# Attention's groups that are normalised by DMA: reciprocals, factors, multiplication and stores moved to earlier units; feed forward's roots put between its row additions

## The chip, the cores and the metric

One Trainium2 chip, all eight cores. Each core computes two of the sixteen batch entries and nothing is exchanged between cores. The metric is the device time in microseconds (us) of the slowest core; the profile shows one execution, on its slowest core, core 0.

## The reference, cut to what matters

Two layers of "cross attention, then feed forward", each added to the residual x. The change touches the second layer only:

```
q, k, v = Wq z + bq, Wk c + bk, Wv c + bv      # z = layernorm(x), c = the context; 16 heads of 16
amap    = softmax(mask * (q.k)/4 - (1-mask) * 1e6) * mask
x       = x + tanh(g) * (amap v)
x4      = layernorm(x) as 4 experts' rows; gate, up = x4 @ gate_up_proj
x       = x + tanh(g) * ((silu(gate) * up) @ down_proj)
```

Everything is float32. The softmax's denominator is a sum over 512 positions and the division is made after the product with v.

## The kernel before, in words

The first layer (a long convolution and a mixture of experts) fills the first 240 us. Then `attention_phase` and `ffn_phase` run as one block, each engine with an instruction list of its own, in an order written out by hand. An engine, and SyncE's queue too, does its list strictly in order: a wait at its head holds back all that stands behind it.

**Units and groups.** Attention has 32 (batch entry, head) pairs in 16 units of two heads (UNITS). A unit is eight steps, i = 0 to 7. TensorE's loop makes, in round u, the eight score products of unit u (L1437, tile psS, three buffers), and, two units behind, e = u - 2, the eight transposed score products of unit e (L1448, psB), after which ScalarE takes the exponentials (L1368). VectorE takes one maximum for every psS (L1507), eight for a unit; TensorE goes on with psS only when VectorE has freed one. The maxima of unit u are turned by TensorE in round u + 1, step 2, copied by ScalarE (L1325) and laid out by GpSimd's `diagonals(u)` (L1258), which therefore runs in round u + 1. SyncE's loop counts in e: its steps i = 0 and i = 4 wait for TensorE's b_ok of unit e, that is, for round e + 2, and issue there the fills of later units (`fill`, L1141) and one or two loads of feed forward's weights or rows (`load`, L1166 to L1174).

Two units make a group of four heads, and there are eight groups. The values va have a column of ones, so that the product psO (L1388) holds each head's output and its denominator; ScalarE copies it to osb (`output(g)`, L1331, in round 2g + 6, step 1). The last three groups are turned and divided on VectorE (`divided`). The first five (BY_DMA) go down a ladder over four queues:

1. `denominators(g)`, SyncE L1181: osb to den, 8 KB in pieces of 64 bytes. At the end of e = 2g + 4.
2. `invert(g)`, VectorE L1491 and L1493: waits for that transfer, reciprocal times mask. In unit 2g + 8, step 2; the fifth after all units.
3. `factors(g)`, SyncE L1188: waits for invert, writes 8 KB to DRAM. At the end of e = 2g + 6.
4. `repeated(g)`, SyncE L1194: waits for the factors' landing and for the multiplication of group g - 1 (y_ok), reads the factors back as 256 KB, repeated over 32 partitions. In e = 2g + 8, step 0.
5. `outputs(g)`, GpSimd L1267: waits for that transfer, osb *= rec. In GpSimd's u = 2g + 10 ahead of a weight split, the last two after all units.
6. `store(g)`, SyncE L1201: waits for the multiplication, four transfers of 32 KB into xa. At the end of e = 2g + 9, the fifth after all.

GpSimd also splits feed forward's first weights into a high and a low part (`split`, L1274 and L1276): gate and up in u = 8 to 11, down in u = 12 to 15.

**Feed forward** begins with GpSimd adding the stored groups to the rows x (L1587, four pieces; needs all stores landed), VectorE adding the turned groups (L1745), statistics, and GpSimd's roots (L1590, one for each piece), then the normalised rows are turned and multiplied on TensorE.

Of the kernel before, what the change touches and what calls it, by code (L numbers as in the profile page):

```python
# [44 lines left out]
UNITS = BC * AH // 2  # L45
# [8 lines left out]
FE = 4  # L54
# [1007 lines left out]
def attention_phase(nc, sem, s, d, m, lay, rows2, out):  # L1062
# [10 lines left out]
    BY_DMA = GROUPS - 3  # L1073
# [9 lines left out]
    with ExitStack() as both:  # L1083
# [49 lines left out]
        def fill(eng, u):  # L1133

            b, pair = divmod(u, AH // 2)
            j, within = divmod(pair, AH // 2 // KC)
            if within == 0:
                eng.wait_ge(s["lay_out"][b, 0, j], 16 * 3)
                eng.wait_ge(s["lay_out"][b, 1, j], 16 * 3)
            for n in range(2):  # L1140
                eng.dma_start(operand(u, n, slice(0, 2)).bitcast(F32),  # L1141
                              bass.AP(tensor=lay.tensor, offset=(b * 2 * QROWS * AH + 2 * pair + n) * L,
                                      ap=[[AH * L, QROWS], [QROWS * AH * L, 2], [1, L]])).then_inc(fill_in[u % SLOTS], 16)

        @block.sync
        def _(sp):
# [59 lines left out]
            for e in range(UNITS):  # L1206
                for i in (0, 4):
                    if i == 4 and e == 1:
                        spill_second(1)
                    if i == 0 and 1 <= e < UNITS - SLOTS + 1:  # L1210
                        sp.wait_ge(b_ok, 8 * e)
                        fill(sp, e - 1 + SLOTS)
                    for _ in range(0 if e < 2 else 2 if i == 4 and e < 6 else 1):
                        if n == FE + 6 * LB:
                            break
                        if n == 0:
                            for j in range(KC):
                                sp.wait_ge(s["lay_out"][1, 0, j], 16 * 3)
                        sp.wait_ge(b_ok, 8 * e + i + 1)
                        load(n)  # L1220
                        n += 1
                    if i == 0 and e % 2 == 0 and 4 <= e // 2 < BY_DMA + 4:
                        repeated(e // 2 - 4)
                if e % 2 == 0 and 2 <= e // 2 < BY_DMA + 2:
                    denominators(e // 2 - 2)
                if e % 2 == 0 and 3 <= e // 2 < BY_DMA + 3:
                    factors(e // 2 - 3)
                if e % 2 == 1 and 4 <= e // 2 < BY_DMA + 4:
                    store(e // 2 - 4)
            repeated(BY_DMA - 1)  # L1230
            store(BY_DMA - 1)
            ffn["sync"](sp)

        @block.gpsimd
        def _(pool):
# [57 lines left out]
            for u in range(2, UNITS):  # L1293
                diagonals(u)
                if u == 2:
                    pool.memset(yT[:, 0], 0.0).then_inc(yT0_ok, 1)
                    pool.memset(yT[:, 1:, 0:BY_DMA % TURNED], 0.0).then_inc(yT0_ok, 1)
                if u >= 10 and u % 2 == 0:
                    outputs((u - 10) // 2)
                if 8 <= u < 8 + LB:  # L1300
                    split("gu", u - 8)
                if 12 <= u < 12 + LB:
                    split("dn", u - 12)
            for g in range((UNITS - 10) // 2, BY_DMA):
                outputs(g)
            ffn["gpsimd"](pool)

# [163 lines left out]
        def _(dve):  # L1471
# [23 lines left out]
            for u in range(UNITS):  # L1495
                if u == 1:
                    dve.wait_ge(mc_in, 16)
                    dve.tensor_scalar(mcg[:], mcol[:], th[:, 2:3], None, ALU.mult).then_inc(mcg_ok, 1)
                for i in range(8):
                    k, j = divmod(i, 2)  # L1500
                    n = 8 * u + i
                    if i == 2 and u >= 8 and u % 2 == 0:
                        invert((u - 8) // 2)
                    dve.wait_ge(s_ok, n + 1)
                    if u >= 2:
                        dve.wait_ge(mt_ok, u - 1)
                    dve.tensor_reduce(nmax[:, u % 2, j * P // 2 + k:j * P // 2 + k + 1], psS[n % 3][:], AX.X, ALU.max, negate=True).then_inc(max_ok, 1)  # L1507
# [9 lines left out]
                dve.wait_ge(rmT_ok, n)  # L1517
                dve.tensor_tensor(yT[:, 1:, g % TURNED], turned[:, :, :, 0:HD], rmT[:].unsqueeze(3).broadcast_to((P, LB, GH, HD)), ALU.mult).then_inc(yT_ok, 1)

            invert(BY_DMA - 1)  # L1520
            divided(GROUPS - 3)
            ffn["second_gates"](dve, (0, 1))
            divided(GROUPS - 2)
# [5 lines left out]
def ffn_phase(nc, sem, s, d, m, f, out, ctx):  # L1529
# [52 lines left out]
    def gpsimd(pool):  # L1582
        pool.wait_ge(f["x_in"], 16 * FE)
        f["rows_there"](pool)
        rows = slice(0, f["by_dma"])
        for e in range(FE):
            pool.tensor_tensor(x[rows, e, :], x[rows, e, :], xa[rows, e, :], ALU.add).then_inc(x0_ok, 1)  # L1587
        for e in range(FE):
            pool.wait_ge(vare_ok, e + 1)
            pool.tensor_tensor(rstd[:, e:e + 1], vare[:, e:e + 1], mhalf[:, e:e + 1], ALU.pow).then_inc(rstd_ok, 1)  # L1590
        for e in range(1, FE):
            for k in range(LB):
                pool.wait_ge(dnhi_ok, LB * e + k + 1)
                pool.tensor_tensor(part("dn_lo", e)[:, k, :], raw("dn", e)[:, k, :], part("dn_hi", e)[:, k, :], ALU.subtract).then_inc(dnlo_ok, 1)  # L1594
# [278 lines left out]
```

## Time and profile before

| | us |
|---|---|
| median of 3 runs | 423.89 (422.20 to 425.43) |
| profiled execution: its time | 422.84 |
| its span on core 0, the slowest | 421.1 (other cores 414.2 to 420.1) |
| row additions on GpSimd, core 0 | 364.77 to 369.69 |
| last instruction | 421.1 |

Times in the rows are us from the span's start. PE is TensorE, PEld its weight loads, DVE VectorE, ACT ScalarE, POOL GpSimd, SP or SPq SyncE with its queue. A duration on SPq is that of issuing, not of the transfer. In brackets stands the idle time of the engine before the row, and what ended it. Timeline rows merge equal neighbours (x4).

### The profile page before, as it was taken

The numbers are of one execution on the slowest core, as the hardware profiler recorded it, in microseconds if no ns is written. First come the engines' busy times: TensorE is split into PE (matmuls) and PEld (weight loads), VectorE is DVE, ScalarE is ACT, GpSimd is POOL, SyncE is SP. The second block draws the span as 40 slices with busy tenths as digits, with TensorE's granted clock in tenths as the row PEclk, the third lists the DMA queues.
The fourth block names the chain that finished last, engine by engine and source line by source line (L and its number), as shares of the span: only waits on it lengthen the run. The fifth ranks groups of instructions, "written<-read, shape, count | busy, mean of one in ns | idle before, by whom it ended". The sixth has DMA issues, their size and how long they took to land. (4 is left out here: it accounts for less than half of the span.)

```text
span 421.1 us, 5653 instructions; the slowest of 8 cores (414.2 to 421.1 us)
## 1 busy us (share of the span) xinstructions
PE 365.1 (87%) x1842; PEld 256.5 (61%) x1842; DVE 265.5 (63%) x472; ACT 176.8 (42%) x324; POOL 186.6 (44%) x191
## 2 busy tenths in 40 slices
PE   0889998989899999999997599899998997269796
PEld 0779897868788888889895444333333322147584
DVE  3477678777435471745263357788989948268472
ACT  1351220554224332413032226788777777026070
POOL 2557857439003130312031536523689771427631
PEclk9999999999999999999999655599999999759899
DMA  6699994053955668320106702979964431455041
GB/s 141 156 232 277 257 250 119 2 193 93 358 121 135 169 152 253 126 76 0 40 11 201 177 11 76 231 207 268 242 183 97 111 105 44 101 213 199 0 151 50
DMA packets 28449, 61.38 MB, mean 146 GB/s; under 512 B 5238, under 2 KB 5366, under 8 KB 27648
## 3 DMA queue, kind: packets, MB, share of 16 engines
q1 hardware_dynamic: 26260, 56.07, 47.8%
q10 hardware_dynamic: 2160, 4.96, 4.2%
q8 instruction: 15, 0.25, 0.2%
q14 instruction: 14, 0.11, 0.1%
HBM read 51.76 MB, written 9.61 MB: 146 GB/s over the span
## 5 line engine op out<-in xcount | busy, mean ns | idle before, releaser
L1507 DVE TENSOR_REDUCE att_nmax<-att_psS 128x1 f32<-128x512 f32 x128 | 79.9, 683 | 21.5 <-PE att_psS L1437 21.5
L1368 ACT ACTIVATE att_pt<-att_psB 128x512 f32<-128x512 f32 x128 | 70.1, 601 | 22.5 <-PE att_psB L1448 14.3
L1437 PE MATMUL att_psS<-att_qk 56*128 56x512 f32 x128 | 57.5, 538 | 10.3 <-DMA att_qk<-att_lay 5.5
L1448 PE MATMUL att_psB<-att_qk 56*128 56x512 f32 x128 | 54.9, 507 | 2.0 <-ACT att_pt L1368 2.0
L1437 PEld LDWEIGHTS att_psS<-att_qk 56*128 56x128 f32 x128 | 24.4, 214 | 50.8 <-DVE att_nmax L1507 29.8
L764 POOL TENSOR_TENSOR moe_hid<-moe_hid,cwb 128x512 f32<-128x512 f32 (+1 forms) x15 | 19.5, 1305 | 79.8 <-DVE moe_hid L1030 56.0
L412 PE MATMUL mix_psY<-mix_kv,mix_skew 128*128 128x288 f32 (+3 forms) x256 | 46.8, 340 | 2.7 <-POOL mix_kv L264 1.3
L412 PEld LDWEIGHTS mix_psY<-mix_kv,mix_skew 128*128 128x128 f32 x256 | 42.6, 200 | 7.7 <-POOL mix_kv L264 1.7
L1258 POOL TENSOR_TENSOR att_qk<-att_mrow,ident 4x512 fp32r<-4x512 f32 x32 | 33.0, 1031 | 31.7 <-ACT att_mrow L1325 30.4
L1030 DVE TENSOR_TENSOR moe_hid<-moe_psU,moe_act_g 128x512 f32<-128x512 f32 (+1 forms) x18 | 10.7, 600 | 35.5 <-issue 19.7
L831 ACT ACTIVATE moe_act_g<-moe_psG 128x512 f32<-128x512 f32 (+1 forms) x18 | 9.4, 525 | 56.1 <-PE moe_psG L858 56.1
L1388 PE MATMUL att_psO<-att_pt,att_va 128*32 128x512 f32 x224 | 30.2, 614 | 0.9 <-ACT att_pt L1368 0.5
L1448 PEld LDWEIGHTS att_psB<-att_qk 56*128 56x128 f32 x128 | 23.2, 201 | 10.5 <-issue 5.8
L299 POOL TENSOR_TENSOR mix_zq<-mix_zs 128x176 f32<-128x176 f32 x32 | 18.2, 573 | 16.4 <-DVE mix_zs L554 16.1
L1594 POOL TENSOR_TENSOR ffn_dn_lo<-ffn_dn_raw,ffn_dn_hi 128x512 fp32r<-128x512 f32 x12 | 19.3, 1645 | 10.7 <-ACT ffn_dn_hi L1614 10.7
L541 DVE TENSOR_TENSOR mix_z<-mix_psY,mix_qq 128x256 f32<-128x256 f32 x32 | 13.5, 423 | 15.5 <-PE mix_psY L412 14.1
L856 PE MATMUL moe_psD<-moe_dn_hi,moe_h_hi 128*128 128x512 f32 x48 | 19.0, 395 | 0.0
L857 PE MATMUL moe_psD<-moe_dn_lo,moe_h_hi 128*128 128x512 f32 x48 | 18.9, 395 | 0.0
L858 PE MATMUL moe_psD<-moe_dn_hi,moe_h_lo 128*128 128x512 f32 x48 | 18.9, 394 | 0.0
L1731 DVE TENSOR_TENSOR ffn_gu_lo<-ffn_gu_raw,ffn_gu_hi 128x1024 fp32r<-128x1024 f32 x12 | 17.5, 1488 | 0.4 <-ACT ffn_gu_hi L1601 0.3
L554 DVE TENSOR_TENSOR mix_zs<-mix_psW,mix_z 128x352 f32<-128x352 f32 x32 | 16.4, 514 | 0.0
L856 PE MATMUL moe_psU<-zhi,gu_hi 128*128 128x512 f32 (+1 forms) x48 | 16.3, 339 | 0.0
(314 smaller groups left out, 861.5 us busy)
## 6 DMA issues: line engine op xcount, KB each, us to landing
mix_skew<-taps_pad SPq DMA_DIRECT2D x28, 256.0 KB, 10.3
att_qk<-att_lay SPq DMA_DIRECT2D x32, 224.0 KB
gu_raw<-in_moe_gu SPq DMA_DIRECT2D x4, 1536.0 KB, 9.0
ffn_gu_raw<-in_ffn_gu SPq DMA_DIRECT2D x16, 256.0 KB, 6.7
ffn_gu_raw<-in_ffn_gu SPq DMA_DIRECT2D x8, 512.0 KB, 6.4
moe_dn_raw<-in_moe_dn SPq DMA_DIRECT2D x4, 768.0 KB, 8.9
att_lay<-moe_k_hi SPq DMA_DIRECT2D x12, 256.0 KB, 7.6
cwb<-cw_rows SPq DMA_DIRECT2D x12, 256.0 KB
```

Of the source, the lines that this page charges most:

```text
L412: mm = pe.matmul(psY[h % 3][:, lag * PAIRS:LB * PAIRS], skew[:, h % SKEWS, lag * P:(lag + 1) * P], kv[:, g % 2, h % QUAD, 0:LB - lag, :].r ...
L764: pool.tensor_tensor(hid[:, j % 2, part], hid[:, j % 2, part], cwb[:, u % 2, c, cols], ALU.mult).then_inc(hid2_ok, 1)
L856: pe.matmul(o, w_hi, x_hi, start=first, stop=False)
L857: pe.matmul(o, w_hi, x_lo, start=False, stop=False)
L858: return pe.matmul(o, w_lo, x_hi, start=False, stop=last)
L1258: pool.tensor_tensor(maxrow(u, j).rearrange("p (k c) -> p k c", k=LB), mrow[rows, u % 2, :].unsqueeze(1).broadcast_to((MAXROWS, LB, P)), i ...
L1368: act.activation(pt[:, e % PTS, k, 1 - j, :], psB[(8 * e + i) % 3][:], ACT.Exp).then_inc(exp_ok, 1)
L1388: mm = pe.matmul(psOut(g)[2 * HD * h:2 * HD * (h + 1), :], va[:, b, k, h0 + h, :], pt[:, (2 * g + h // 2) % PTS, k, h % 2, :], start=(k == ...
L1437: pe.matmul(psS[n % 3][:], operand(u, j, 0)[:, cols], operand(u, j, 1), start=True, stop=True).then_inc(s_ok, 1)
L1448: pe.matmul(psB[n % 3][:], operand(e, 1 - j, 1)[:, cols], operand(e, 1 - j, 0), start=True, stop=True).then_inc(b_ok, 1)
L1507: dve.tensor_reduce(nmax[:, u % 2, j * P // 2 + k:j * P // 2 + k + 1], psS[n % 3][:], AX.X, ALU.max, negate=True).then_inc(max_ok, 1)
L1594: pool.tensor_tensor(part("dn_lo", e)[:, k, :], raw("dn", e)[:, k, :], part("dn_hi", e)[:, k, :], ALU.subtract).then_inc(dnlo_ok, 1)
```

## The change

Pair and unit numbers as above; nothing of what is computed changes, and no instruction is added or removed.

- `invert(g)`: from unit 2g + 8, step 2, to unit 2g + 7, step 4; all five are now in the loop.
- `factors(g)`: from the end of e = 2g + 6 to the end of e = 2g + 5.
- `repeated(g)`: from e = 2g + 8, step 0, behind its load, to e = 2g + 6, step 4, ahead of its loads.
- `outputs(g)`: from GpSimd's u = 2g + 10, ahead of the split, to u = 2g + 9, behind the split; the fifth stays after the loop.
- `store(g)`: from the end of e = 2g + 9 to the end of e = 2g + 7, behind `factors(g + 1)`.
- Feed forward's roots: root e comes after row addition e + 1 and no longer after all four.

```diff
--- before.py
+++ after.py
@@ -1210,6 +1210,8 @@
                     if i == 0 and 1 <= e < UNITS - SLOTS + 1:
                         sp.wait_ge(b_ok, 8 * e)
                         fill(sp, e - 1 + SLOTS)
+                    if i == 4 and e % 2 == 0 and 3 <= e // 2 < BY_DMA + 3:
+                        repeated(e // 2 - 3)
                     for _ in range(0 if e < 2 else 2 if i == 4 and e < 6 else 1):
                         if n == FE + 6 * LB:
                             break
@@ -1219,16 +1221,12 @@
                         sp.wait_ge(b_ok, 8 * e + i + 1)
                         load(n)
                         n += 1
-                    if i == 0 and e % 2 == 0 and 4 <= e // 2 < BY_DMA + 4:
-                        repeated(e // 2 - 4)
                 if e % 2 == 0 and 2 <= e // 2 < BY_DMA + 2:
                     denominators(e // 2 - 2)
-                if e % 2 == 0 and 3 <= e // 2 < BY_DMA + 3:
-                    factors(e // 2 - 3)
-                if e % 2 == 1 and 4 <= e // 2 < BY_DMA + 4:
-                    store(e // 2 - 4)
-            repeated(BY_DMA - 1)
-            store(BY_DMA - 1)
+                if e % 2 == 1 and 2 <= e // 2 < BY_DMA + 2:
+                    factors(e // 2 - 2)
+                if e % 2 == 1 and 3 <= e // 2 < BY_DMA + 3:
+                    store(e // 2 - 3)
             ffn["sync"](sp)
 
         @block.gpsimd
@@ -1295,13 +1293,13 @@
                 if u == 2:
                     pool.memset(yT[:, 0], 0.0).then_inc(yT0_ok, 1)
                     pool.memset(yT[:, 1:, 0:BY_DMA % TURNED], 0.0).then_inc(yT0_ok, 1)
-                if u >= 10 and u % 2 == 0:
-                    outputs((u - 10) // 2)
                 if 8 <= u < 8 + LB:
                     split("gu", u - 8)
                 if 12 <= u < 12 + LB:
                     split("dn", u - 12)
-            for g in range((UNITS - 10) // 2, BY_DMA):
+                if u >= 9 and u % 2 == 1:
+                    outputs((u - 9) // 2)
+            for g in range((UNITS - 8) // 2, BY_DMA):
                 outputs(g)
             ffn["gpsimd"](pool)
 
@@ -1499,8 +1497,8 @@
                 for i in range(8):
                     k, j = divmod(i, 2)
                     n = 8 * u + i
-                    if i == 2 and u >= 8 and u % 2 == 0:
-                        invert((u - 8) // 2)
+                    if i == 4 and 7 <= u < 7 + 2 * BY_DMA and u % 2 == 1:
+                        invert((u - 7) // 2)
                     dve.wait_ge(s_ok, n + 1)
                     if u >= 2:
                         dve.wait_ge(mt_ok, u - 1)
@@ -1517,7 +1515,6 @@
                 dve.wait_ge(rmT_ok, n)
                 dve.tensor_tensor(yT[:, 1:, g % TURNED], turned[:, :, :, 0:HD], rmT[:].unsqueeze(3).broadcast_to((P, LB, GH, HD)), ALU.mult).then_inc(yT_ok, 1)
 
-            invert(BY_DMA - 1)
             divided(GROUPS - 3)
             ffn["second_gates"](dve, (0, 1))
             divided(GROUPS - 2)
@@ -1583,11 +1580,12 @@
         pool.wait_ge(f["x_in"], 16 * FE)
         f["rows_there"](pool)
         rows = slice(0, f["by_dma"])
-        for e in range(FE):
-            pool.tensor_tensor(x[rows, e, :], x[rows, e, :], xa[rows, e, :], ALU.add).then_inc(x0_ok, 1)
-        for e in range(FE):
-            pool.wait_ge(vare_ok, e + 1)
-            pool.tensor_tensor(rstd[:, e:e + 1], vare[:, e:e + 1], mhalf[:, e:e + 1], ALU.pow).then_inc(rstd_ok, 1)
+        for e in range(FE + 1):
+            if e < FE:
+                pool.tensor_tensor(x[rows, e, :], x[rows, e, :], xa[rows, e, :], ALU.add).then_inc(x0_ok, 1)
+            if e > 0:
+                pool.wait_ge(vare_ok, e)
+                pool.tensor_tensor(rstd[:, e - 1:e], vare[:, e - 1:e], mhalf[:, e - 1:e], ALU.pow).then_inc(rstd_ok, 1)
         for e in range(1, FE):
             for k in range(LB):
                 pool.wait_ge(dnhi_ok, LB * e + k + 1)
```

## Rows read from the trace of the kernel before

**Rows 1.** The page of the profile: its head, and the chain's shares by engine.
```profile
span 421.1 us, 5653 instructions; the slowest of 8 cores (414.2 to 421.1 us)
...
PE 23%; DMA 10%; DVE 4%; POOL 3%; SPq 2%; issue 2%; ACT 1%; DVEq 0%; POOLq 0%; ACTq 0%
```

**Rows 2.** The chain of waits: start us, us, engine, tile and line.
```profile
285.45 9.06 DMA att_den<-att_osb
...
353.63 4.73 DMA att_rec<-att_rec_rows
358.50 1.29 POOL att_osb L1267
...
361.82 2.79 DMA ffn_xa<-att_osb
364.77 4.92 POOL ffn_x L1587 x4
369.69 0.53 POOL ffn_rstd L1590
```

**Rows 3.** SyncE's queue in order of time: start us, us of issuing, line, transfer.
```profile
302.83 0.78 SPq L1141 DMA_DIRECT2D att_qk<-att_lay  x2
...
315.84 2.77 SPq L1201 DMA_DIRECT2D ffn_xa<-att_osb  x4
318.65 0.44 SPq L1174 DMA_DIRECT2D ffn_dn_raw<-in_ffn_dn  x1
319.19 0.57 SPq L1194 DMA_DIRECT2D att_rec<-att_rec_rows  x1
319.80 0.47 SPq L1174 DMA_DIRECT2D ffn_dn_raw<-in_ffn_dn  x1
320.37 0.57 SPq L1181 DMA_DIRECT2D att_den<-att_osb  x1
```

**Rows 4.** VectorE in order of time: units 7, 9, 11, 13, 15; reciprocals; a variance.
```profile
289.95 2.48 DVE L1507 TENSOR_REDUCE att_nmax<-att_psS 128x1 f32<-128x512 f32 x4 [0.22 <-PE att_psS L1437]
...
294.54 0.25 DVE L1491 RECIPROCAL att_rden<-att_den 128x16 f32<-128x16 f32 x1 [0.59 <-DMA att_den<-att_osb]
...
301.52 2.48 DVE L1507 TENSOR_REDUCE att_nmax<-att_psS 128x1 f32<-128x512 f32 x4 [0.22 <-PE att_psS L1437]
...
313.02 2.48 DVE L1507 TENSOR_REDUCE att_nmax<-att_psS 128x1 f32<-128x512 f32 x4 [0.21 <-PE att_psS L1437]
...
317.21 2.07 DVE L1493 TENSOR_TENSOR att_rden<-att_rden,att_mden 128x16 f32<-128x16 f32 x1
...
325.79 2.48 DVE L1507 TENSOR_REDUCE att_nmax<-att_psS 128x1 f32<-128x512 f32 x4 [0.22 <-PE att_psS L1437]
...
337.59 2.48 DVE L1507 TENSOR_REDUCE att_nmax<-att_psS 128x1 f32<-128x512 f32 x4 [0.22 <-PE att_psS L1437]
...
367.73 0.15 DVE L1753 TENSOR_SCALAR ffn_vare<-ffn_mv 128x1 f32<-128x1 f32 x1
```

**Rows 5.** GpSimd in order of time: casts and subtractions of the weight splits.
```profile
308.86 1.04 POOL L1274 CAST ffn_gu_hi<-ffn_gu_raw 128x1024 fp32r<-128x1024 f32 x1
309.98 2.38 POOL L1276 TENSOR_TENSOR ffn_gu_lo<-ffn_gu_raw,ffn_gu_hi 128x1024 fp32r<-128x1024 f32 x1
...
316.87 2.38 POOL L1276 TENSOR_TENSOR ffn_gu_lo<-ffn_gu_raw,ffn_gu_hi 128x1024 fp32r<-128x1024 f32 x1
...
333.22 0.61 POOL L1274 CAST ffn_dn_hi<-ffn_dn_raw 128x512 fp32r<-128x512 f32 x1
333.91 1.28 POOL L1276 TENSOR_TENSOR ffn_dn_lo<-ffn_dn_raw,ffn_dn_hi 128x512 fp32r<-128x512 f32 x1
```

**Rows 6.** The tile att_rec_rows: us from a factor store's issue to its landing.
```profile
DMA to landing us min/median/max: 4.3/6.3/7.7
```

**Rows 7.** TensorE in order of time: the first turning back.
```profile
358.28 0.72 PE L1412 MATMUL att_psB<-ident,att_yT 128*128 128x128 f32 x4 [1.11 <-DVE att_yT L1518]
```

**Rows 8.** Stretches of core 0: us, busy (x count) by engine, clock, DMA share, GB/s.
```profile
370.00:380.00 10.00, 7.75 (x27) 6.04 (x28) 7.46 (x14) 3.82 (x6) 1.31 (x3) 0.62 0.38 160
```

## The prediction

> **What bounds the kernel now.** I read the page first, then the chain of waits, then the queues of SyncE, VectorE and GpSimd in order of time. The span is 421.1 us, and on the chain TensorE has 23% and DMA 10% [rows 1]: the end is set by handovers as much as by products. The chain's late part is the ladder of the five groups that go by DMA. The fifth group's factors are fetched from 353.63 in 4.73 us, multiplied at 358.50, stored, the last store lands 2.79 us after its issue, and only at 364.77 do the row additions start [rows 2]. TensorE had turned the other groups back by 359.0 [rows 7]. So some 7 us at the end belong to the ladder. Ahead of that, the reader is to see how tightly VectorE's reductions follow each other, with 0.2 us between fours [rows 4]: attention has no slack in which VectorE could wait unpunished.
>
> **The change, part by part.** I call the start of unit 2g + 7's fifth reduction (step 4) the place of group g, for that is where its reciprocal goes. The places are 289.95, 301.52, 313.02, 325.79 and 337.59 [rows 4], 11.5, 12.8 and 11.8 us apart from the second on. Whatever delays a place delays all of attention, since psS has three buffers and TensorE's list is in order.
>
> *Group 0.* Its denominators are issued at 285.45 and land 9.06 us later, at 294.51 [rows 2]; VectorE waited for them even at the old, later position, its reciprocal standing at 294.54 [rows 4]. The new place is 289.95: a stall of 4.6 us.
>
> *Group 1.* The factors of group 0 now go out at about 295.1; such a store lands after 4.3 to 7.7, median 6.3 us [rows 6], so at 301.4. `repeated(0)` waits for that in e = 6, ahead of a load and of `denominators(1)`: with 0.57 and 0.47 us for them [rows 3], these are issued at 302.5. For the latency of 8 KB in a full queue I take 5.3, midway between the 4.3 and the 6.3 of rows 6; the ends are 2.79 and 9.06 [rows 2]. The reciprocal is at 307.8, 6.3 us behind its place (group 0's stall included).
>
> *Groups 2 to 4: the circle.* Here the change costs most. `store(g - 1)` now stands on SyncE at the end of e = 2g + 5, where TensorE is in round 2g + 7, but the multiplication it waits for is in GpSimd's u = 2g + 7, which runs in round 2g + 8, behind `diagonals` and behind the weight split. SyncE stands until then. Behind the store wait the four stores, in e = 8 a fill, a load, `repeated(g)`, a load, and `denominators(g + 1)`, for which VectorE stands at the place of g + 1. (`repeated(g)` waits for the same multiplication.) From one place to the next:
> - place to the end of GpSimd's split: 309.98 + 2.38 - 301.52 = 10.84 us [rows 4, 5];
> - multiplication 1.29 [rows 2];
> - stores, load, repetition, load up to the issue of the denominators: 320.37 - 315.84 = 4.53; a fill in e = 8 adds 0.78 [rows 3];
> - their landing: behind a repetition that was issued 1.18 us earlier [rows 3] and takes 4.73 even in an empty queue [rows 2], so not under 3.5; I take the 4.3 of rows 6, the same 8 KB in a light queue, as SyncE has been silent for some 10 us. Ends 2.79 and 9.06.
>
> That makes 21.7 us to group 2 and 21.0 to group 3. For group 4 the split is that of the down weights, 1.97 instead of 3.50 us [rows 5]: 19.4. Against 11.5, 12.8 and 11.8 this is 10.2 + 8.2 + 7.6 = 26.0 us. Group 4's place comes at 337.59 + 6.3 + 26.0 = 369.9.
>
> *The tail.* From there: 9.3 to the end of the last split, 1.29 multiplication, 2.77 for four stores [rows 3], `repeated(4)` from issue to multiplication 358.50 - 353.63 = 4.87, and multiplication to row additions 364.77 - 358.50 = 6.27 [rows 2]: 24.5, so 394.4 against 364.77, +29.6 us. Before, this stretch was 27.2; 2.7 us is what the earlier ladder gives. TensorE's turning back is over 21.4 us after the place (359.0 - 337.59 [rows 7, 4]) and is not what ends last.
>
> *The roots.* The first root waited for all four additions, until 369.69 [rows 2]; its variance was there at 367.88 [rows 4]. In between the additions it starts then, and addition 3, 0.6 us late, is not needed before the next piece's statistics are done: -1.7.
>
> *The clock.* TensorE stands some 8 us at each of three stalls; after the 10.4 us before feed forward it was granted 0.62 in 370 to 380, thus partly 1.2 GHz [rows 8]. Of the 10.84, what lies ahead of the split is 7.3 us; TensorE has only a part of it and VectorE's four ready reductions another. Each stall can cost 0 to 7.3 more; I take 0.3 each, 1 in all, for those reductions and handovers carry most of it.
>
> VectorE's second instruction of a reciprocal took 2.07 us at 317.21, to 319.28; GpSimd's subtraction, begun at 316.87, ended at 319.25 [rows 4, 5]. By the Trainium skill (SBUF — State Buffer, Who interferes with whom) a VectorE instruction with two inputs in SBUF and a GpSimd one that reads it exclude each other for a whole instruction. The trace agrees. By that rule the new place, away from the 2.38 us subtractions, would save up to 1.9 us in group 2; I count nothing, since the place now follows a stall.
>
> The Trainium skill (SBUF — State Buffer, The DMA setup-cost knee) gives every transfer a fixed cost of roughly 2 us. With 2.0 for the three landings, an estimate from that page, the sum would be 6.9 us lower, 444.8; the rows have 4.3 at least for this size [rows 6].
>
> **Sum.** +29.6 - 1.7 + 1.0 = +28.9 on the profiled execution's 422.84 makes 451.7. The median, 423.89, is 1.05 above that execution; I predict 452 for the runs.
>
> **Rivals.**
> - *Faster: the ladder moves up and the new waits are harmless* (SyncE late, nobody needs it). Turning back at 359.0 would bound; VectorE's first row addition at 359.1 instead of 366.0, and 1.7 from the roots: 414.2. For it: the ladder does end last now. Against it: a queue in strict order with the denominators behind the store. It decides if denominators land within about 5 us of an issue that no store delays. 4%.
> - *No change: only the reciprocals stall, the stores don't block.* +6.3, nothing for groups 2 to 4, -8.6 at the end: 420.5, up to 425 with a later stall of 2 us each. 4%.
> - *Slower, but by one circle:* the store blocks once, +6.3 + 10.2, then SyncE's catching up absorbs it, and -5 at the end: about 434. Against: the wait is tied to the previous place, so it comes again each pair. 7%.
> - *Slower still: the clock.* The row of the 10.4 us wait shows 0.62 behind it [rows 8]. If every stall is followed by 1.2 GHz that TensorE can't hide, 5 us for each of three: 467. The Trainium skill (TensorE: Matmul & The Clock Gate, HAM oscillation) describes this, every burst behind a wait beginning at half clock. 5%.
>
> My forecast has 80%. The range 437 to 464 goes from landings of 2.8 us (-4.5) with a milder first stall, and nearly down to the one-circle case, to landings of 6.3 (+6) with a clock cost of 5. Below 1% a measurement of this kernel can't tell a change from none. Faster 4%, same 4%, slower 92%.
>
> **What would show it.** VectorE idle before the reciprocals by some 5, 2, 10, 8 and 8 us, released by att_den; SyncE's stores waiting 8 to 10 us for GpSimd's multiplication, each `denominators` directly behind them; places some 20 us apart from the third on; row additions near 394; first root before the third addition. Wrong would be: denominators of groups 2 to 4 issued before the multiplication, or VectorE's gaps under 3 us.

## The result and the profile after

The changed kernel takes 470.53 us (median of 4, 468.83 to 473.50), the kernel before 423.94 beside it: 1.111 times as long, interval 1.104 to 1.118. Slower was forecast, by 28; it is slower by 47, beyond the range's upper end of 464. The direction and the mechanism held, the size did not. Some executions of every kernel are a few per cent longer, with a lower clock on one half of the chip; medians are over all executions, ratios and intervals over the others, so the two differ a little.

The page of the changed kernel, whose slowest core is now core 5: the head, the chain's shares by tile and line (where the profiled execution ends last), and the group of the reciprocals with the idle time of VectorE before them.

```profile
span 467.1 us, 5656 instructions; the slowest of 8 cores (456.9 to 467.1 us)
...
DMA att_den<-att_osb 7%; PE att_psS L1435 6%; PE att_psO L1386 5%; DMA att_qk<-att_lay 3%; SPq L1201 2%; DVE att_nmax L1505 2%; PE att_psB L1446 1%; POOL att_qk L1256 1%; POOL att_osb L1265 1%; DMA att_rec<-att_rec_rows 1%; PE ffn_psD L1655 1%; PE ffn_psG L1655 1%; PE ffn_psD L1657 1%; PE ffn_psD L1656 1%; DVE ffn_gu_lo L1729 1%
...
L1489 DVE RECIPROCAL att_rden<-att_den 128x16 f32<-128x16 f32 x5 | 1.3, 251 | 39.6 <-DMA att_den<-att_osb 39.6
```

Before, no group of reciprocals stood among the costly ones; now VectorE waits 39.6 us in all for the denominators, and 7% of the span is the landing of att_den on the chain. VectorE in order of time shows where. These answer to the places of [rows 4].

```profile
293.90 0.25 DVE L1489 RECIPROCAL att_rden<-att_den 128x16 f32<-128x16 f32 x1 [6.37 <-DMA att_den<-att_osb]
...
308.54 0.24 DVE L1489 RECIPROCAL att_rden<-att_den 128x16 f32<-128x16 f32 x1
308.82 0.90 DVE L1491 TENSOR_TENSOR att_rden<-att_rden,att_mden 128x16 f32<-128x16 f32 x1
...
334.71 0.25 DVE L1489 RECIPROCAL att_rden<-att_den 128x16 f32<-128x16 f32 x1 [13.78 <-DMA att_den<-att_osb]
...
360.04 0.25 DVE L1489 RECIPROCAL att_rden<-att_den 128x16 f32<-128x16 f32 x1 [10.60 <-DMA att_den<-att_osb]
...
383.37 0.25 DVE L1489 RECIPROCAL att_rden<-att_den 128x16 f32<-128x16 f32 x1 [8.82 <-DMA att_den<-att_osb]
```

The waits are 6.4 us in group 0 (1.4 to 3.7 on the other seven cores), none in group 1, then 13.8, 10.6 and 8.8. The reciprocals, which stood some 11 to 13 us apart, are now 26.2, 25.3 and 23.3 us apart from group 1 on. SyncE's queue around group 2, the same transfers as in [rows 3]:

```profile
309.75 0.33 SPq L1188 DMA_DIRECT2D att_rec_rows<-att_rden  x1
321.75 2.79 SPq L1201 DMA_DIRECT2D ffn_xa<-att_osb  x4
324.58 0.95 SPq L1141 DMA_DIRECT2D att_qk<-att_lay  x2
325.58 0.42 SPq L1171 DMA_DIRECT2D ffn_gu_raw<-in_ffn_gu  x1
326.10 0.57 SPq L1194 DMA_DIRECT2D att_rec<-att_rec_rows  x1
326.71 0.50 SPq L1171 DMA_DIRECT2D ffn_gu_raw<-in_ffn_gu  x1
327.31 0.57 SPq L1181 DMA_DIRECT2D att_den<-att_osb  x1
```

The factors of group 1 go out at 309.75; the next thing is `store(0)`, 12.0 us later. Behind its four transfers come the fill, a load, the repetition, a load, and only then, at 327.31, the denominators that VectorE has been waiting for since 320.9. GpSimd shows what the store waited for [rows 5]:

```profile
307.55 2.14 POOL L1256 TENSOR_TENSOR att_qk<-att_mrow,ident 4x512 fp32r<-4x512 f32 x2 [4.78 <-ACT att_mrow L1323]
...
318.10 2.39 POOL L1274 TENSOR_TENSOR ffn_gu_lo<-ffn_gu_raw,ffn_gu_hi 128x1024 fp32r<-128x1024 f32 x1
320.44 1.29 POOL L1265 TENSOR_TENSOR att_osb<-att_osb,att_rec 128x512 f32<-128x512 f32 x1
...
341.38 2.14 POOL L1256 TENSOR_TENSOR att_qk<-att_mrow,ident 4x512 fp32r<-4x512 f32 x2 [14.04 <-ACT att_mrow L1323]
...
347.03 1.30 POOL L1265 TENSOR_TENSOR att_osb<-att_osb,att_rec 128x512 f32<-128x512 f32 x1
...
395.50 1.28 POOL L1265 TENSOR_TENSOR att_osb<-att_osb,att_rec 128x512 f32<-128x512 f32 x1
...
411.67 2.48 POOL L1585 TENSOR_TENSOR ffn_x<-ffn_x,ffn_xa 80x512 f32<-80x512 f32 x2 [4.97 <-DMA ffn_xa<-att_osb]
```

Diagonals, the weight split to 320.49, the multiplication of group 0, and 0.02 us after its end the store. The last row is the row additions: 411.67 against 364.77 [rows 2]; on the eight cores they start at 402.3 to 411.7, and at 358.8 to 364.8 before. SyncE's waits (line waited for: us in total, times, longest) between 290 and 412:

```profile
SPq L1201 <- POOL att_osb L1265: 54.9, 5, 12.8
```

These were 20.1 us, the longest 5.7, before. And the stretches of core 5 (columns as in [rows 8]) show a second price:

```profile
319.00:335.00 16.00, 2.56 (x18) 0.83 (x16) 2.18 (x6) 2.77 (x7) 8.12 (x6) 0.67 0.42 119
335.00:341.00 6.00, 5.17 (x19) 1.90 (x19) 3.85 (x7) 2.39 (x5) 0.00 (x0) 0.50 0.02 4
```

TensorE is busy 2.6 of 16 us, and in the 6 us behind the wait it is granted 0.50, that is 1.2 GHz, while being busy 5.2 of them. What that costs is measured further down.

### The profile page after: what moved, and what is told of

Read it like the earlier page. It is cut to its first block, busy times and chain, and to the rows that moved or that the text cites. A ratio compares the mean times of both kernels' runs of the same rounds, so it can differ in the third digit from the quotient of the medians.

```text
span 467.1 us, 5656 instructions; the slowest of 8 cores (456.9 to 467.1 us)
## 1 busy us (share of the span) xinstructions
PE 378.0 (81%) x1842; PEld 259.4 (56%) x1842; DVE 264.8 (57%) x472; ACT 176.8 (38%) x324; POOL 187.3 (40%) x191
## 4 chain that ended last, share of the span: by engine, by line
PE 23%; DMA 11%; DVE 4%; POOL 4%; SPq 4%; issue 3%; ACT 1%; POOLq 0%; DVEq 0%; ACTq 0%
DMA att_den<-att_osb 7%; PE att_psS L1435 6%; PE att_psO L1386 5%; DMA att_qk<-att_lay 3%; SPq L1201 2%; DVE att_nmax L1505 2%; PE att_psB L1446 1%; POOL att_qk L1256 1%; POOL att_osb L1265 1%; DMA att_rec<-att_rec_rows 1%; PE ffn_psD L1655 1%; PE ffn_psG L1655 1%; PE ffn_psD L1657 1%; PE ffn_psD L1656 1%; DVE ffn_gu_lo L1729 1%
## 5 line engine op out<-in xcount | busy, mean ns | idle before, releaser
L1435 PE MATMUL att_psS<-att_qk 56*128 56x512 f32 x128 | 61.4, 574 | 47.7 <-DVE att_nmax L1505 45.0
L1435 PEld LDWEIGHTS att_psS<-att_qk 56*128 56x128 f32 x128 | 26.4, 233 | 93.1 <-DVE att_nmax L1505 74.4
L1446 PE MATMUL att_psB<-att_qk 56*128 56x512 f32 x128 | 60.4, 560 | 1.0 <-ACT att_pt L1366 0.9
L1386 PE MATMUL att_psO<-att_pt,att_va 128*32 128x512 f32 x224 | 36.6, 734 | 0.7 <-ACT att_pt L1366 0.5
L1446 PEld LDWEIGHTS att_psB<-att_qk 56*128 56x128 f32 x128 | 25.5, 225 | 11.3 <-issue 6.1
L1489 DVE RECIPROCAL att_rden<-att_den 128x16 f32<-128x16 f32 x5 | 1.3, 251 | 39.6 <-DMA att_den<-att_osb 39.6
L1592 POOL TENSOR_TENSOR ffn_dn_lo<-ffn_dn_raw,ffn_dn_hi 128x512 fp32r<-128x512 f32 x12 | 19.3, 1645 | 10.6 <-ACT ffn_dn_hi L1612 10.6
```

What stands on the lines that cost most here:

```text
L1386: mm = pe.matmul(psOut(g)[2 * HD * h:2 * HD * (h + 1), :], va[:, b, k, h0 + h, :], pt[:, (2 * g + h // 2) % PTS, k, h % 2, :], start=(k == ...
L1435: pe.matmul(psS[n % 3][:], operand(u, j, 0)[:, cols], operand(u, j, 1), start=True, stop=True).then_inc(s_ok, 1)
L1446: pe.matmul(psB[n % 3][:], operand(e, 1 - j, 1)[:, cols], operand(e, 1 - j, 0), start=True, stop=True).then_inc(b_ok, 1)
```

## The experiments

Ratios are to runs of the kernel before on the same chip; these had medians of 430.4 us (beside the kernels with denominators ahead, denominators from ScalarE, multiplication ahead and 50 extra products), 427.3 (stores back, reciprocals alone, roots alone, the version meant to beat both) and 425.4 (74, 58 and 48 extra products and the two reordered ends). The changed kernel itself was not run again beside them. Where two of my kernels are compared I use the trace, above all the time from group 1's reciprocal to the row additions, called the stretch: 308.54 to 411.67, 103.1 us, in the changed kernel (101.9 to 103.4 on its eight cores, mean 102.6).

**Denominators ahead in SyncE's list**

```diff
+                if e % 2 == 0 and 2 <= e // 2 < BY_DMA + 2:
+                    denominators(e // 2 - 2)
                 for i in (0, 4):
 ...
-                if e % 2 == 0 and 2 <= e // 2 < BY_DMA + 2:
-                    denominators(e // 2 - 2)
```

> The changed kernel, but SyncE issues denominators(g) at the start of e = 2g + 4, ahead of that unit's fill, loads and repetition, instead of at its end. They still stand behind the store of group g - 2 and its wait. Theory (circle of waits; the landing is long because of the transfers issued just ahead of it): from one place to the next 2.7, 1.8 and 1.7 us of issuing fall away, and the landing, 7.4, 7.2 and 6.7 us in the changed kernel, comes down to about 4; group 0's stall shrinks by some 4 us too. Sum about -19: 451. Rival (8 KB in 64-byte pieces need their 7 us whatever is ahead): only the issuing falls away, about 464 with unchanged landings of 7 us. Rival (the store's wait is not what holds): no change.

Measured: 447.67, ratio 1.033 (1.022 to 1.044), where the changed kernel has 1.111. SyncE's queue, then VectorE:

```profile
323.26 2.77 SPq L1201 DMA_DIRECT2D ffn_xa<-att_osb  x4
326.13 0.57 SPq L1181 DMA_DIRECT2D att_den<-att_osb  x1
```

```profile
328.37 0.25 DVE L1489 RECIPROCAL att_rden<-att_den 128x16 f32<-128x16 f32 x1 [5.93 <-DMA att_den<-att_osb]
```

Denominators directly behind the store reach VectorE 2.24 us after their issue, against 7.4 in the changed kernel. So the rival that 64-byte pieces need their 7 us is out. The trace's DMA records say the same: in the changed kernel the pieces of group 2 begin to move only at 332.9, 5.6 us after their issue, and have moved by 334.2. The landing is long through what is issued just ahead, 0.8 to 1.2 MB of loads, repetition and, in group 2 alone, a fill. It does not follow the bytes in proportion: the fill's 0.46 MB make 7.4 out of 7.2. The stretch is 81.5 to 82.2 us on all eight cores (303.4 to 385.3 on core 5), 21 shorter, and seven cores do not wait for group 0's denominators at all. The gain is larger than expected, since I had taken a landing of 4.

**Denominators from ScalarE's queue**

```diff
-                if e % 2 == 0 and 2 <= e // 2 < BY_DMA + 2:
-                    denominators(e // 2 - 2)
 ...
                 act.activation(osb[:, g % OUTS, :], psOut(g)[:], ACT.Copy).then_inc(osb_ok, 1)
+                if g < BY_DMA:
+                    act.wait_ge(osb_ok, g + 1)
+                    if g > 0:
+                        act.wait_ge(rden_ok, g)
+                    act.dma_start(den[:], osb[HD:P:2 * HD, g % OUTS, :]).then_inc(den_in, 16)
```

> The changed kernel, but the denominators are issued from ScalarE's queue right behind the copy of the output, so that they no longer stand behind SyncE's wait for the multiplication. SyncE's order is otherwise that of the changed kernel, its waits of some 10 us for the multiplication included. Theory (the loss is the denominators' place behind that wait): VectorE no longer waits for groups 2 to 4, the circle is open and the earlier ladder shows at the end: 415 to 425, about 418. Rival (the wait on SyncE itself costs, by late repetitions, loads and stores): 440 or more, with GpSimd or TensorE waiting for transfers.

Measured: 437.86, ratio 1.019 (1.013 to 1.025). In its profile VectorE waits for denominators once, 2.0 us, in group 0; SyncE still stands 12.4 us for the multiplication (311.5 to 323.9). With that wait left in place and the denominators taken from behind it, over four fifths of the loss is gone. Neither number was quite right: 438 lies between theory and rival. A part of what stays is the rival's: from VectorE's waits between 285 and 390,

```profile
DVE att_rden L1492 <- DMA att_rec_rows<-att_rden: 2.7, 1, 2.7
```

`invert(g)` waits not only for its denominators, the one wait that the ladder names, but also for the landing of the factors of group g - 1, which are read out of the tile that it overwrites. The factors of group 2 now go out at 330.60, behind all that SyncE had held back, and VectorE waits 2.7 us for them in group 3 (2.5 to 2.9 on all eight cores). Another part is taken apart below, with the version meant to beat both.

**Multiplication ahead of the split**

```diff
+                if u >= 9 and u % 2 == 1:
+                    outputs((u - 9) // 2)
                 if 8 <= u < 8 + LB:
                     split("gu", u - 8)
 ...
-                if u >= 9 and u % 2 == 1:
-                    outputs((u - 9) // 2)
```

> The changed kernel, but GpSimd multiplies ahead of the weight split of that unit, not behind it. Theory (circle from place to place): the split, 3.5, 3.5 and 2.0 us, and 2.0 at the tail, falls out of the way from place to store: -11, about 459, and TensorE's cold stretches stay. Rival (VectorE's waits are bound by the landing, which starts from something other than the multiplication): no change, 470.

Measured: 464.96, ratio 1.077 (1.067 to 1.086). On core 0 the stretch is 302.2 to 393.7, 91.5 us, 11.6 less (90.5 to 93.0 on the eight cores): the split's 11 us were in the circle.

**Stores back at their old position**

```diff
-                if e % 2 == 1 and 3 <= e // 2 < BY_DMA + 3:
-                    store(e // 2 - 3)
+                if e % 2 == 1 and 4 <= e // 2 < BY_DMA + 4:
+                    store(e // 2 - 4)
+            store(BY_DMA - 1)
```

> The changed kernel with the stores back at the end of e = 2g + 9. repeated(g) stays in e = 2g + 6, step 4, ahead of the denominators, and waits for the same multiplication of group g - 1. Theory (two waits on one event): SyncE is held by the repetition instead, the circle stays closed; only the four stores' issue, 2.7 us, and the fill and one load ahead of the repetition leave it, and the landing has less ahead of it: -3.5 to -5 for each of three, less at the tail: about 458. Rival (the store's wait alone is the fault): 425.

Measured: 454.61, ratio 1.066 (1.058 to 1.074). SyncE's waits between 290 and 392:

```profile
SPq L1193 <- POOL att_osb L1266: 34.7, 4, 9.8
```

L1193 is the repetition, which in the changed kernel had no wait for GpSimd left, because the store had taken it. The circle stays closed with the store out of it; two waits hang on one event, and undoing one only moves the loss to the other. On core 0 the stretch is 312.0 to 396.7, 84.7 us, 18 less, more than expected: with four stores, a load and a fill fewer ahead the landing also comes down, to 5.2 to 5.5.

**Reciprocals alone, in the kernel before**

```diff
-                    if i == 2 and u >= 8 and u % 2 == 0:
-                        invert((u - 8) // 2)
+                    if i == 4 and 7 <= u < 7 + 2 * BY_DMA and u % 2 == 1:
+                        invert((u - 7) // 2)
 ...
-            invert(BY_DMA - 1)
```

> The kernel before, with only the reciprocals moved half a pair earlier, to unit 2g + 7, step 4; SyncE's and GpSimd's orders are those of before. Theory: VectorE stalls where the denominators have not landed: 4.6 us in group 0 and, with the queue drained by that, 0 to 1 us in each later group; the factors still go out at their old position, so little is won: +5 to +8, about 430. Rival (the stall alone makes the loss of the changed kernel): 460 or more. Rival (slack swallows it): 424.

Measured: 440.64, ratio 1.037 (1.028 to 1.046), by which it is +15.6 us: twice what I expected. Group 0 is as foreseen (VectorE waits 4.5 us on its core 6), but the later groups lose too. SyncE's queue there, then VectorE:

```profile
342.75 2.67 SPq L1201 DMA_DIRECT2D ffn_xa<-att_osb  x4
...
346.35 0.57 SPq L1194 DMA_DIRECT2D att_rec<-att_rec_rows  x1
...
347.88 0.58 SPq L1181 DMA_DIRECT2D att_den<-att_osb  x1
348.55 0.83 SPq L1188 DMA_DIRECT2D att_rec_rows<-att_rden  x1
```

```profile
354.61 0.25 DVE L1491 RECIPROCAL att_rden<-att_den 128x16 f32<-128x16 f32 x1 [1.99 <-DMA att_rec_rows<-att_rden]
```

The last denominators are issued at 347.88, behind the store of group 2 and a repetition, but the profile has another transfer land last: the factors of group 3, still at their old place behind the denominators (348.55), whose tile the reciprocal overwrites. VectorE waits 1.99 us for them, and 1.06 and 1.12 in the two groups before. The reciprocal cannot move alone: the transfers around it were placed for the old date. With group 0's 4.5 these waits are 8.7 us on that core; the rest of the 15.6 was not taken apart.

**TensorE kept busy in the waits**

```diff
+                        if u in (11, 13, 15) and i == 7:
+                            for _ in range(50):
+                                pe.matmul(psM[:, P:], operand(u, j, 0)[:, cols], operand(u, j, 1)[:, P:], start=True, stop=True)
```

> The changed kernel with 50 extra products of 384 columns (into unused columns of psM, never read) in units 11, 13 and 15, where TensorE stands waiting for VectorE; they are done before the wait ends. It adds work and takes nothing away. Theory (part of what the prediction missed is the clock: in the changed kernel the stretch behind each wait is granted 0.50, and from the place to the diagonals it takes 6.7 us where before it took 5.1): granted clock 1.0 behind the waits, 1.5 us less in each of three circles and 2 at the tail, about 464. Rival (that part is handovers, not the clock): 470 or a little more.

> The changed kernel again with extra products of 384 columns while TensorE waits, now 74, 58 and 48 of them (units 11, 13, 15) at 0.177 us each, so that they fill the waits of 14.3, 11 and 9 us but for about 1 us. With 50 the stretch behind the first two waits was still granted 0.50 and behind the third 1.0, where the multiplication came 10.7 us after the reciprocal, against 12.1 in the changed kernel. Theory (a wait costs a second time, through the clock behind it): granted clock near 1.0 behind all three, multiplication 10.7 to 11 us behind the reciprocal in each, units 12 and 14 back at 6.2 from 7.7 us: 4 to 6 us less than the changed kernel. Rival (the clock falls again soon whatever TensorE did): as the changed kernel.

Measured: 470.93, ratio 1.096 (1.090 to 1.103) with 50; 471.49, ratio 1.106 (1.099 to 1.112) with 74, 58 and 48. The whole times hardly tell; the trace of the first kernel does. Core 7, columns as in [rows 8], then VectorE's reciprocals and GpSimd's multiplications:

```profile
342.00:348.00 6.00, 6.00 (x25) 1.61 (x18) 2.73 (x5) 3.73 (x8) 1.95 (x2) 0.50 0.00 0
...
366.00:372.00 6.00, 5.43 (x35) 2.11 (x35) 4.96 (x9) 5.73 (x12) 2.98 (x4) 1.00 0.00 0
...
390.00:396.00 6.00, 5.85 (x25) 1.39 (x21) 0.00 (x0) 3.91 (x8) 1.45 (x2) 0.50 0.00 1
```

```profile
339.29 0.25 DVE L1492 RECIPROCAL att_rden<-att_den 128x16 f32<-128x16 f32 x1 [15.11 <-DMA att_den<-att_osb]
...
363.29 0.25 DVE L1492 RECIPROCAL att_rden<-att_den 128x16 f32<-128x16 f32 x1 [9.31 <-DMA att_den<-att_osb]
...
386.46 0.25 DVE L1492 RECIPROCAL att_rden<-att_den 128x16 f32<-128x16 f32 x1 [11.51 <-DMA att_den<-att_osb]
```

```profile
351.62 1.28 POOL L1265 TENSOR_TENSOR att_osb<-att_osb,att_rec 128x512 f32<-128x512 f32 x1
...
372.93 1.28 POOL L1265 TENSOR_TENSOR att_osb<-att_osb,att_rec 128x512 f32<-128x512 f32 x1
...
398.59 1.28 POOL L1265 TENSOR_TENSOR att_osb<-att_osb,att_rec 128x512 f32<-128x512 f32 x1
```

Behind the second wait TensorE kept 1.00 (the stretch 366 to 372), and from reciprocal to multiplication it took 9.64 us; the changed kernel at half clock took 10.81 there (360.04 to 370.85), with the same split. Behind the first and third the clock fell: 12.33 and 12.13, as in the changed kernel. On core 2 of the same kernel it was the last wait behind which the clock stayed (1.00 from 382 to 388): 9.71 us instead of 12.13. (On core 5 it stayed there too, but the extra products ran 1.1 us longer into the way behind the reciprocal, and it took 10.74.) In the kernel with 74, 58 and 48, core 4 kept the clock behind the first wait (11.18 us against 12.32) and lost it behind the second (10.81, as unchanged); behind the third it kept it at first (0.87 from 384 to 390, then 0.57) and took 10.99. So the price of half clock is shown: 1.2 us from reciprocal to multiplication behind each of the first two long waits, and 2.4 behind the last.

What it gives in all is less than the 4 to 6 us expected. The stretch, as the mean of eight cores, is 102.6 us in the changed kernel, 101.6 with 50 products and 100.6 with 74, 58 and 48. The whole times do not settle it: neither median is below the changed kernel's 470.53, while the first kernel's ratio is (1.090 to 1.103 against 1.104 to 1.118), each measured beside other runs of the kernel before. And the clock was not to be had behind every wait: with 74, 58 and 48 each core kept 1.00 in the microseconds behind one of its three, and which one differed from core to core.

**The roots alone, in the kernel before** (the diff is the second half of the change)

> The kernel before, with only the roots put between the row additions. Theory: the first root starts at its variance, 367.9 instead of 369.65, and all behind it moves by 1.7: 422.2. Rival (feed forward's start is hidden behind the weights' splits): no change, 423.9.

Measured: 427.06 beside 427.25, ratio 1.002 (0.997 to 1.006): nothing. GpSimd, VectorE and TensorE of core 0:

```profile
366.36 2.48 POOL L1588 TENSOR_TENSOR ffn_x<-ffn_x,ffn_xa 80x512 f32<-80x512 f32 x2 [5.00 <-DMA ffn_xa<-att_osb]
369.56 0.56 POOL L1591 TENSOR_TENSOR ffn_rstd<-ffn_vare,mhalf 128x1 f32<-128x1 f32 x1 [0.72 <-DVE ffn_vare L1754]
370.08 1.26 POOL L1588 TENSOR_TENSOR ffn_x<-ffn_x,ffn_xa 80x512 f32<-80x512 f32 x1
```

```profile
370.24 1.39 DVE L1758 TENSOR_SCALAR ffn_xa<-ffn_x,ffn_mv,ffn_rstd 128x512 f32<-128x512 f32 x1
```

```profile
371.68 1.11 PE L1665 MATMUL ffn_psT<-ident,ffn_xa 128*128 128x128 f32 x4 [8.29 <-DVE ffn_xa L1758]
...
379.07 0.63 PE L1660 MATMUL ffn_psG<-ffn_gu_hi,ffn_zlo 128*128 128x512 f32 x1
...
380.20 0.48 PE L1658 MATMUL ffn_psU<-ffn_gu_hi,ffn_zhi 128*128 128x512 f32 x1
```

The first root does start early, 3.2 us behind the additions' start and not 4.9. But the normalisation behind it takes 1.39 us where it took 0.55 before: it ends at 371.63, just after GpSimd's third addition (370.08 + 1.26), which the change has put there. TensorE begins 5.3 us behind the additions' start, 6.1 before. And the first products run at 1.2 GHz (0.43 us apart) until 380.2, 13.8 us behind that start; before, TensorE left the low clock 12.6 behind it. At the last instruction nothing is left: 56.3 us from the additions' start in both, and as the mean of eight cores 55.9 against 55.8.

**A version meant to beat both, and the ladder's last steps alone**

```diff
 ...
+                    if i == 0 and e % 2 == 1 and 3 <= e // 2 < BY_DMA + 3:
+                        repeated(e // 2 - 3)
+                    if i == 0 and e % 2 == 1 and 4 <= e // 2 < BY_DMA + 4:
+                        store(e // 2 - 4)
 ...
```

The rest of its edit is in the words of the expectation.

> A version meant to beat both: denominators from ScalarE's queue behind the output's copy, reciprocals and factors as in the changed kernel, repeated(g) in e = 2g + 7, step 0, behind its load, store(g) right behind repeated(g + 1) in e = 2g + 9, the multiplication ahead of the split in u = 2g + 9, roots between the additions. Every wait of SyncE then comes later than what it waits for. Theory: attention as long as before or a little shorter, the row additions from about 359 instead of 364.8, bound by TensorE's turning back, and 1.7 for the roots: 415. Rival (the denominators on a second queue take as long as on the first and VectorE still waits in group 0): 420. Rival (ScalarE's issues of 0.6 us delay its exponentials): 425.

Measured: 427.72, ratio 1.002 (0.999 to 1.006). The fault of the changed kernel is gone, yet attention is longer than before. VectorE of core 7:

```profile
310.55 0.90 DVE L1495 TENSOR_TENSOR att_rden<-att_rden,att_mden 128x16 f32<-128x16 f32 x1
...
320.68 2.48 DVE L1509 TENSOR_REDUCE att_nmax<-att_psS 128x1 f32<-128x512 f32 x4 [0.73 <-PE att_psS L1439]
```

Two rows that come in each pair: the product after the reciprocal takes 0.90 us, as it does in the changed kernel at 308.82, since GpSimd is in `diagonals` then; and VectorE waits 0.73 us for psS in the fours ahead of the reciprocal. The second comes with ScalarE's issue of the denominators: in the same place the other kernel that issues them there waits 0.7 us too, and those that issue them from SyncE (the changed kernel, denominators ahead, reciprocals alone) wait 0.22. By which way the issue delays psS was not followed. The reciprocals are 12.8 us apart from group 1 on, against 11.6 on the mean of the eight cores before. Over the pairs this gives back what the end wins.

So the last kernels leave the first groups alone and reorder only what ends the ladder:

```diff
-                    if i == 0 and e % 2 == 0 and 4 <= e // 2 < BY_DMA + 4:
+                    if i == 0 and e % 2 == 0 and 4 <= e // 2 < BY_DMA + 2:
                         repeated(e // 2 - 4)
 ...
-                if e % 2 == 0 and 3 <= e // 2 < BY_DMA + 3:
+                if e % 2 == 0 and 3 <= e // 2 < BY_DMA + 2:
                     factors(e // 2 - 3)
+                if e == UNITS - 3:
+                    repeated(BY_DMA - 2)
+                    factors(BY_DMA - 1)
+                if e == UNITS - 1:
+                    repeated(BY_DMA - 1)
                 if e % 2 == 1 and 4 <= e // 2 < BY_DMA + 4:
                     store(e // 2 - 4)
-            repeated(BY_DMA - 1)
             store(BY_DMA - 1)
 ...
+                if u == UNITS - 1:
+                    outputs(BY_DMA - 2)
 ...
```

> The kernel before, with only the last steps of its ladder in another order; the reciprocals, the first three groups and the roots are untouched. SyncE at the end of e = 13: repeated(3), factors(4), then store(2); at the end of e = 15: repeated(4), then store(3). GpSimd multiplies group 3 in u = 15, ahead of the split. No wait stands ahead of something that is due. Theory: repeated(3) goes out at 341.3 instead of 344.1, factors(4) at 342 instead of 344.75, multiplication 3 at 346.5 instead of 348.95, repeated(4) at 347.8 instead of 353.6, row additions at 359 instead of 364.8, which TensorE's turning back, over at 359.0, bounds too: -5.5, so 418 to 419 where before has 424. Rival (a shorter way to feed forward is given back by the clock, as with the roots alone): -2 or less.

> As the kernel with the ladder's last steps reordered, with the roots between the additions as well. Theory: no further gain, for the roots alone gave none (TensorE began 0.75 us earlier and stayed at half clock 2 us longer); -5.5 in all. Rival (now that TensorE waits a shorter time, the roots' 0.75 to 1.7 us show): -7.

Measured: 422.23, ratio 0.990 (0.985 to 0.995), and with the roots 421.33, 0.991 (0.988 to 0.994). This beats the kernel before by some 4 us, a little less than the 5.5 expected. The roots add nothing that the ratios can tell. SyncE and GpSimd of core 0:

```profile
341.95 0.55 SPq L1194 DMA_DIRECT2D att_rec<-att_rec_rows  x1
...
343.07 2.72 SPq L1201 DMA_DIRECT2D ffn_xa<-att_osb  x4
349.04 0.56 SPq L1194 DMA_DIRECT2D att_rec<-att_rec_rows  x1
```

```profile
347.70 1.27 POOL L1271 TENSOR_TENSOR att_osb<-att_osb,att_rec 128x512 f32<-128x512 f32 x1 [1.13 <-DMA att_rec<-att_rec_rows]
...
355.18 1.28 POOL L1271 TENSOR_TENSOR att_osb<-att_osb,att_rec 128x512 f32<-128x512 f32 x1 [3.97 <-DMA att_rec<-att_rec_rows]
361.45 4.93 POOL L1592 TENSOR_TENSOR ffn_x<-ffn_x,ffn_xa 80x512 f32<-80x512 f32 x4 [4.99 <-DMA ffn_xa<-att_osb]
```

The last repetition goes out at 349.04, 4.6 us earlier than in [rows 2], at once behind the multiplication of group 3, but takes 6.1 us to reach GpSimd, where it took 4.9 (353.63 to 358.50). The stores of group 3 are issued 0.6 us behind it and share the queue with it now, which is the likely reason; it was not tested. The row additions start at 361.45, 3.3 us earlier; counted from group 1's reciprocal, as the mean of eight cores, it is 55.8 us against 58.7 before.

## Why the prediction was right or wrong

**Right: the circle.** SyncE's store stands a round ahead of its multiplication, the denominators stand behind it, VectorE stands for them, and the multiplication waits for VectorE's next maxima. The order of the waits, their places and the repetition's second wait were as written; taking the denominators, the split or the store out of the circle shortened it each time.

**Wrong: its size.** Row additions were forecast at 394.4 and came at 411.67, 17.3 us later. By the sum's own terms, core 5 against the forecast:

- *the landing of the denominators*, 4.3 taken for groups 2 to 4: 7.4, 7.2 and 6.7, together 8.4 us too little. This is the term that failed most. I took the fastest 8 KB transfer of [rows 6] as the model because SyncE had been silent; but SyncE sends stores, fill, loads and repetition at once when it is let go, and the denominators come last of them. 2.24 us with them ahead shows it. A better bound stood in [rows 2]: a repetition alone took 4.73, and the loads around it had to be added. The Trainium skill (SBUF — State Buffer, The DMA setup-cost knee) has a fixed cost of roughly 2 us for each transfer; the 2.24 agrees with it for a queue with only the stores ahead, and the 7.4 shows that here it was not the term that mattered.
- *the clock*, 0.3 for each wait: 1.1 us behind each of the first two long waits (from place to multiplication 10.84 forecast and 11.9 measured, then 9.3 and 10.4), and 2.4 behind the last: about 4.7 us, of which 1.0 was counted. The extra products show that it is the clock: where they kept it and were done in time, 1.2 and 2.4 us came back. The row of the 10.4 us wait [rows 8] stood in the prediction, and its price was argued away.
- *the reciprocals' own time*, left out between place and split: 1.1 us in group 1, 0.4 in each other, 2.3 together.
- the rest: 0.7 in group 1's place, 0.3 in the last repetition, 0.6 from multiplication to additions, 0.3 in issues and handovers.

That is 17.3 us. Less the 1.0 of clock that the sum held apart, and with 0.8 behind the additions (57.2 us from there to the end of the execution where 56.4 was forecast), it makes the 17.1 us between 451.7 and the profiled execution's 468.83. (451.7 and the 1.05 to the median make 452.8; 452 was written.)

**Wrong: group 1.** A wait of 2 us on VectorE was forecast; there is none. In the DMA records its denominators, issued at 303.92, had moved by 305.6, long before the reciprocal, in a queue that group 0's wait had drained. The pair still took 14.6 us, for TensorE was granted 0.50 behind that wait (295 to 301). The place, 307.8 forecast and 308.54 measured, is right by two errors.

**Wrong: the roots.** -1.7 was forecast. The start of the root is as forecast, the gain is not: of the 1.7 us, 0.8 goes to the normalisation that now collides with an addition, and behind TensorE's earlier start the rest is gone by the time it leaves the low clock, so far as the kernel with the roots alone shows; that kernel gained nothing measurable.

**Wrong: the part that I gave no cost.** I quoted the Trainium skill (SBUF — State Buffer, Who interferes with whom) for a gain of up to 1.9 us and counted nothing. The traces agree with the rule itself but with the other sign: in group 1 the new place lies in `diagonals`, so the product takes 0.90 us at 308.82 until 309.72, GpSimd's two instructions ending at 309.69. The normalisation behind the roots has no second tile as input, and yet it too is long while an addition runs.

**The rivals.** "No change" (420.5 to 425) fell: the stores do block. "By one circle" (434) fell: all three came. "Slower still by the clock" (467) came nearest the number, but by the landing more than by the clock; the clock's part was a third of what that rival had. Of the faster rival the end's 2.7 us was there in kind: the reordered end alone is worth 1%. The range was too narrow upward since it let the landing reach 6.3 only, though [rows 2] held 9.06.

## What to carry to other kernels

Before a step is moved ahead on a queue, date its wait in the rounds of the engine that releases it, and list all that stands behind it there: here a store moved two rounds earlier while its multiplication moved one, and VectorE's denominators were behind it. Look also for what else an instruction waits for: the reciprocal waited for a second transfer, which reads the tile that it overwrites, and moving it made that one late. When a queue has been held back, price a transfer behind it by what is released ahead of it, not by its own size alone. A wait of TensorE was paid twice here, once as the wait and once at half clock behind it. And only the last steps of this ladder were worth moving, for the early groups had time.

## What the runs showed of the hardware

- An 8 KB transfer in 64-byte pieces reached VectorE 2.24 us after its issue with nothing but stores just ahead, 5.2 to 5.5 us behind a repetition and a load issued within 1.2 us, and 6.7 and 7.2 us with four stores and another load ahead of those; with a fill besides it was 7.4.
- Extra products in a wait did not keep TensorE at 2.4 GHz reliably: with 74, 58 and 48 of them each core was granted 1.00 in the microseconds behind one of three waits, not the same one on all. Where the clock stayed and the extra products were done in time, the way from reciprocal to multiplication was 1.2 us shorter, 2.4 behind the last wait.
- A VectorE normalisation of 512 columns took 1.39 instead of 0.55 us when a GpSimd addition had begun 0.16 us before it, and ended 0.3 us after that addition.
